# A selective scan beside a mixture of experts: a reordered prologue, one unit pattern, and a half-width last chunk

## The chip, the cores and the metric

The kernel runs on one core of a Trainium2 chip. The metric is device microseconds of one launch, as the median of a few executions. One more execution was taken with the hardware profiler; all durations of single instructions come from that.

## The reference

For 2 batches of 512 tokens with 256 features, all fp32, the layer norm `xn` of `x` feeds two branches, and the result is `x` plus both:

```python
# scan branch
x_dbl = einsum('bld,kd->blk', xn, W_xproj)            # 64 + 16 + 16 columns
delta = softplus(einsum('blr,dr->bld', x_dbl[..., :64], W_dt) + b_dt)
h = exp(delta * A) * h + delta * Bmat * xn            # step over l, 16 states per feature
y = sum_n(h * Cmat) + D * xn
# expert branch: 8 experts of 176 units, top 2 of the softmax, and a shared expert of 704
C = top-2 router weights, zero for the other experts
moe = sum_e C[:, e] * (silu(xn @ Wg[e]) * (xn @ Wu[e])) @ Wd[e]
shared = sigmoid(xn @ Wsg) * ((silu(xn @ Sg) * (xn @ Su)) @ Sd)
out = x + y + moe + shared
```

## The kernel before

Tokens lie on the free axis (512 of a batch) for everything but the normalisation. The 704 + 8 x 176 hidden units are cut into 17 chunks of 128 (`m`), each mixed from the shared expert and all eight experts by one of two patterns, so a chunk has a fixed row of gate weights per token (`cb`, made by `replicate`, `turn_gates`, `gates`). A step `k` is a chunk for one batch; 34 steps go in the order of the list `FFN`. A chunk's weights come in one DMA (`load_w`, four slots); ScalarE rounds them to their high part (`high_w`), GpSimd subtracts to get the low part (`low_w`), and TensorE multiplies in three passes: high by high, high by low, low by high.

The engines each have a hand-written order, and semaphores tie them:

- TensorE, per step: `up(k)` and `gated(k)` (6 matmuls each, L732), `turn_y(s)` (8 transposes, L769, that add the scan's products into the batch's accumulator) and `down(k-1)` (8 matmul instructions, L760, into the same accumulator).
- VectorE, per step: for two halves of the features a scan in place in PSUM (L596) and the product with C, `weigh_h` (L605); then `weigh_up(k)` (L613), the gate weight times `up`, and `silu(k)` (L620). Step `k` scans state `s = k - 2` of 32 (16 states for each batch).
- ScalarE: `decay` (L441), the exponential into the bank that the scan then works in; `tanh(k)` (L452); `high_w` (L409).
- GpSimd: `drive(s)` (L309), u times B; `hidden(k)` (L339); `low_w` (L283); later `skip_mul` and `skip_add` for D times xn.
- SyncE issues the DMAs in order: weights, then per state a row of B and one of C, spread over the partitions (`load_b`, `load_c`).

PSUM has eight banks: two for the decay and the scan, one for `gated` (G), one for `up` (U), two for each batch's accumulator. In the prologue banks are lent to the transposed x, the projection (`PROJ`), the router's columns and softplus' input (`Z`).

In the prologue of before the order is: normalise batch 0, project, softplus and `u`; routing of batch 0 (`route`) behind that; on TensorE `up(0)`, `gated(0)`, then `turn_x(1)` of batch 1, whose normalising GpSimd does (L321). For steps 0 and 1 the `up` result is copied raw by ScalarE (`raw_up`) and weighted by GpSimd (`weigh`), since the gate weights are not there yet. Batch 1 is projected and routed in steps 1 to 4.

## Time and profile before

| | us |
|---|---|
| median of 3 runs (223.75 to 224.33) | 223.78 |
| time of the profiled execution | 224.14 |
| its span, first to last instruction | 221.9 |
| TensorE busy | 203.6 |
| VectorE busy | 191.3 |
| GpSimd busy | 164.9 |
| ScalarE busy | 91.5 |

PE is TensorE's matmuls, PEld its weight loads, DVE VectorE, ACT ScalarE, POOL GpSimd; a name with q is that engine's queue. A start is in us from the first instruction. The ends of matmuls are modelled, so two starts in a row say more than a duration. A line number is one of the kernel before.

### The profile page before, as it was taken

Reading aid. Unit: us, or ns where it says so; the run is one execution under the profiler, and the core shown is the slowest. Engines: PE = TensorE matmul, PEld = TensorE weight load, DVE = VectorE, ACT = ScalarE, POOL = GpSimd, SP = SyncE. Lnnn points to the kernel's source line nnn. Section 1 sums busy time; section 2 is a strip of 40 time slices with the busy share of each in tenths; the row PEclk is TensorE's granted clock in tenths of the full one; section 3 lists DMA queues with packets and bytes.
Section 4 is the critical chain, followed back from the end, with each engine's and each line's share of the span. In section 5 each row is a group of like instructions: output and inputs, shape, how many; then the busy total and the mean of one; then the engine's idle time right before and its main releaser. Section 6 shows DMA issues by size and latency. Waiting matters only on the chain.

```text
span 221.9 us, 3068 instructions
## 1 busy us (share of the span) xinstructions
PE 203.6 (92%) x1014; PEld 164.9 (74%) x1014; DVE 191.3 (86%) x277; ACT 91.5 (41%) x149; POOL 164.9 (74%) x116
## 2 busy tenths in 40 slices
PE   7695869698799899999999999999999999999992
PEld 3243546587688688888888888888888888888871
DVE  2899845899997999999999998999999999999963
ACT  2698317921533353443434343434343434343310
POOL 4249805968667799999999999998896969696520
PEclk9998599999999999999999999999999999999999
DMA  6919003120215447171725344544526164310005
GB/s 199 337 58 251 0 11 95 50 73 22 95 51 173 123 164 252 24 240 49 211 73 190 107 153 109 154 122 139 172 93 192 68 192 133 113 62 3 0 0 189
DMA packets 14589, 26.31 MB, mean 119 GB/s; under 512 B 1645, under 2 KB 4142, under 8 KB 14574
## 3 DMA queue, kind: packets, MB, share of 16 engines
q1 hardware_dynamic: 14302, 25.86, 38.0%
q10 hardware_dynamic: 272, 0.26, 0.3%
q8 instruction: 8, 0.13, 0.3%
q14 instruction: 7, 0.06, 0.1%
HBM read 24.93 MB, written 1.18 MB: 118 GB/s over the span
## 4 chain that ended last, share of the span: by engine, by line
PE 71%; DVE 14%; issue 5%; POOL 4%; DMA 3%; ACT 1%; POOLq 1%; DVEq 0%; SPq 0%
PE ps L732 35%; PE ps L760 22%; PE ps L769 11%; DVE ps L596 4%; PE ps L700 2%; POOL xn L321 2%; DMA xt<-x 1%; DMA w_r<-w 1%; POOL bx L309 1%; DVE hc L605 1%; DVE gate L579 1%; PE ps L691 1%; DVE stats L514 1%; DVE proj L551 1%; DVE rt L530 1%
## 5 line engine op out<-in xcount | busy, mean ns | idle before, releaser
L596 DVE TENSOR_TENSOR_SCAN ps<-ps,bx 128x512 f32<-128x512 f32 x64 | 78.3, 1223 | 1.0 <-POOL bx L309 1.0
L309 POOL TENSOR_TENSOR bx<-u,bb 128x1024 f32<-128x1024 f32 x31 | 74.4, 2400 | 0.0
L441 ACT ACTIVATE ps<-delta,A 128x512 f32<-128x512 f32 x64 | 44.1, 689 | 65.4 <-DVE hc L605 65.4
L760 PE MATMUL ps<-w_r,hid 128*128 128x256 f32 x272 | 64.6, 380 | 2.4 <-POOL hid L339 2.4
L339 POOL TENSOR_TENSOR hid<-ag,qs 128x512 f32<-128x512 f32 x34 | 44.1, 1296 | 27.5 <-DVE ag L620 27.2
L732 PE MATMUL ps<-xh,wg_h 128*128 128x512 f32 x136 | 60.5, 445 | 0.6 <-DVE qs L613 0.6
L760 PEld LDWEIGHTS ps<-w_r,hid 128*128 128x128 f32 x272 | 49.0, 190 | 9.1 <-issue 3.8
L732 PE MATMUL ps<-xh,wg_l 128*128 128x512 f32 x136 | 53.8, 396 | 0.0
L732 PE MATMUL ps<-xl,wg_h 128*128 128x512 f32 x136 | 53.5, 393 | 0.0
L605 DVE TENSOR_TENSOR hc<-ps,cc 128x512 f32<-128x512 f32 x64 | 44.2, 691 | 2.2
L452 ACT ACTIVATE th<-ps 128x512 f32<-128x512 f32 x34 | 20.3, 597 | 40.1 <-PE ps L732 40.1
L769 PE MATMUL ps<-con,hc 128*128 128x128 f32 x256 | 33.7, 273 | 2.0 <-DVE hc L605 2.0
L620 DVE SCALAR_TENSOR_TENSOR ag<-th,ps 128x512 f32<-128x512 f32 x34 | 23.3, 686 | 13.5 <-ACT th L452 13.5
L769 PEld LDWEIGHTS ps<-con,hc 128*128 128x128 f32 x256 | 29.8, 140 | 6.6 <-DVE hc L605 2.6
L732 PEld LDWEIGHTS ps<-xh,wg_h 128*128 128x128 f32 x136 | 25.9, 190 | 6.4 <-issue 1.5
L732 PEld LDWEIGHTS ps<-xh,wg_l 128*128 128x128 f32 x136 | 25.8, 190 | 5.8
L732 PEld LDWEIGHTS ps<-xl,wg_h 128*128 128x128 f32 x136 | 25.9, 191 | 5.5 <-issue 0.5
L283 POOL TENSOR_TENSOR wg_l<-w_r,wg_h 128x512 fp32r<-128x512 f32 x17 | 21.8, 1282 | 10.8 <-ACT wg_h L409 10.8
L613 DVE TENSOR_TENSOR qs<-ps,cb 128x512 f32<-128x512 f32 x32 | 21.8, 681 | 2.6 <-POOL hid L339 2.6
L409 ACT ACTIVATE wg_h<-w_r 128x512 fp32r<-128x512 f32 x17 | 10.4, 618 | 1.7 <-DMA w_r<-w 1.7
L328 POOL TENSOR_TENSOR qs<-qs,cb 128x512 f32<-128x512 f32 x2 | 2.6, 1279 | 8.8 <-ACT cb L430 8.8
L691 PE MATMUL ps<-con,xn 128*128 128x128 f32 x16 | 3.4, 330 | 5.0 <-POOL xn L321 3.1
(72 smaller groups left out, 110.6 us busy)
## 6 DMA issues: line engine op xcount, KB each, us to landing
bb<-rows SPq DMA_DIRECT2D x32, 256.0 KB, 3.9
cc<-rows SPq DMA_DIRECT2D x32, 256.0 KB, 3.7
w_r<-w SPq DMA_DIRECT2D x17, 384.0 KB, 3.1
out<-xt SPq DMA_DIRECT2D x4, 256.0 KB, 2.2
xt<-x SPq DMA_DIRECT2D x1, 512.0 KB, 5.5
xt<-x ACTq DMA_DIRECT2D x1, 256.0 KB, 3.6
xt<-x SPq DMA_DIRECT2D x1, 256.0 KB, 3.3
dsk<-dskip SPq DMA_DIRECT2D x1, 128.0 KB, 6.6
```

The source lines that it names most:

```text
L283: pool.tensor_tensor(wg_l[:, s, :], w_r[:, s, 0:2 * KC * P], wg_h[:, s, :].bitcast(F32), ALU.subtract)\
L309: pool.tensor_tensor(bx[:, s % 2, :, :], u[:, :, tokens(b)], bs[:, None, :].to_broadcast([P, KC, L]), ALU.mult).then_inc(bx_ready, KC)
L339: pool.tensor_tensor(hid[:, k % 2, :], ag[:, k % 2, :], qs[:, k % 2, :], ALU.mult).then_inc(hid_ready, 1)
L441: act.activation(ps[:, DA + kc, :], delta[:, kc, tokens(b)], ACT.Exp, scale=A[:, kc * N + n:kc * N + n + 1]).then_inc(dA_ready, 1)
L452: act.activation(th[:, k % 2, :], ps[:, G, :], ACT.Tanh, scale=0.5).then_inc(th_ready, 1)
L596: dve.tensor_tensor_scan(ps[:, DA + kc, :], ps[:, DA + kc, :], bx[:, s % 2, kc, :], 0.0, ALU.mult, ALU.add).then_inc(scanned, 1)
L605: dve.tensor_tensor(hc[:, s % 2, kc, :], ps[:, DA + kc, :], cc[:, s % 3, :], ALU.mult)\
L613: dve.tensor_tensor(qs[:, k % 2, :], ps[:, U, :], cb[:, pattern(m), b, :], ALU.mult)\
L620: dve.scalar_tensor_tensor(ag[:, k % 2, :], th[:, k % 2, :], 1.0, ps[:, G, :], ALU.add, ALU.mult)\
L732: last = pe.matmul(ps[:, bank, :], gate_up(wt, m, which, kc), xs[:, kc, tokens(b)], start=kc == 0 and k == 0, stop=kc == KC - 1 and k == 2)
L760: last = pe.matmul(acc(b)[:, j, :], hid[:, k % 2, j * P:(j + 1) * P], w_r[:, m % WS, 2 * KC * P:], start=first and j % 2 == 0, stop=True, ...
L769: last = pe.matmul(acc(b)[:, j, kc * P:(kc + 1) * P], hc[:, s % 2, kc, j * P:(j + 1) * P], ident, is_transpose=True, start=False, stop=Tru ...
```

## The change

- One unit pattern: 16 chunks of 40 shared units and 11 of each expert, and a 17th with the 64 remaining shared units, gate and up side by side in one group of 6 matmuls. That chunk's gate weights are copied to the upper partitions by DMA (`spread_shared`).
- Order of steps: the first 7 chunks for batch 0, the same for batch 1, chunks 7 to 14 by turns, then 15 and 16 for each batch. Seven weight slots instead of four.
- The scan runs one step behind the chunk instead of two, and `down(k-1)` comes ahead of `turn_y(k-1)`.
- Routing is rewritten as `logits` and `choose`, with PSUM as scratch, and comes ahead of `make_delta`; `high_w(1)` comes ahead of the table load, and GpSimd waits for `nm_ready` between `low_w(1)` and `low_w(2)`.
- Steps 1 and 3 use the two banks of batch 1's accumulator for `gated` and `up`. `raw_up` and `weigh` are gone.
- Batch 1: ScalarE normalises, TensorE turns x after step 4, projects in step 5; routing in steps 6 and 7; softplus on ScalarE in steps 7 and 8 (`take_z`, `soft_exp_both`, `soft_log_both`), the rest on GpSimd in steps 10 to 15.
- The end: `finish(0)` takes the place of a scan in the last step, `hidden_last` is on VectorE, the first half of `finish(1)` waits for half of `down`, and the last store is issued by ScalarE.

```diff
+SHARED, EACH = 40, 11
+FULL = 16
+CHUNKS = FULL + 1
+HALF = 64
+WS = 7
...
+FFN = [(m, b) for b in range(NB) for m in range(WS)] + [(m, b) for m in range(WS, FULL - 1) for b in range(NB)]
+FFN += [(m, b) for b in range(NB) for m in (FULL - 1, FULL)]
...
+def whole(k):
+    return FFN[k][0] < FULL
...
+        def banks(k):
+            return (ACC + 2, ACC + 3) if k in (1, 3) else (G, U)
+
+        def gate_rows(k):
+            return ps[:, banks(k)[0], :] if whole(k) else ps[0:HALF, U, :]
+
+        def up_rows(k):
+            return ps[:, banks(k)[1], :] if whole(k) else ps[HALF:P, U, :]
+
+        def units(t, k):
+            return t[:, k % 2, :] if whole(k) else t[0:HALF, k % 2, :]
...
+        def routing(b):
+            scratch = ps[:, PROJ[b], :]
+            differ = scratch[:, 0:TB * E * E].rearrange("p (t a b) -> p t a b", t=TB, a=E)
+            beats = scratch[:, TB * E * E:].rearrange("p (t a b) -> p t a b", t=TB, a=E)
+            rank = scratch[:, 0:TB * E].rearrange("p (t a) -> p t a", t=TB)
+            chosen = scratch[:, 2 * TB * E:3 * TB * E].rearrange("p (t a) -> p t a", t=TB)
+            return differ, beats, rank, chosen
...
+            def spread_shared(b):
+                sp.wait_ge(cb_ready, b + 1)
+                sp.dma_start(cbs[HALF:HALF + SHARED, b, :], cb[0:SHARED, b, :]).then_inc(cbs_in, 16)
+                sp.dma_start(cbs[HALF + SHARED:P, b, :], cb[0:HALF - SHARED, b, :]).then_inc(cbs_in, 16)
...
+            for m in range(1, 4):
+                load_w(m)
+            save_rows(0)
+            load_b(0)
+            load_c(0)
+            load_b(1)
+            load_w(4)
...
+            for m in range(5, WS):
...
+                s = k - 1
+                if s + 3 < S:
...
+                if k == 8:
+                    save_rows(1)
+                if k == 9:
+                    for b in range(NB):
+                        spread_shared(b)
...
+                r = rep[:, b, :, :]
+                pool.tensor_copy(r[:, :, 0:SHARED], rsum[:, t, 1:2].to_broadcast([P, TB, SHARED]))
+                pool.tensor_copy(r[:, :, SHARED:P].rearrange("p t (e f) -> p t e f", e=E),
+                                 gate[:, t, :, None].to_broadcast([P, TB, E, EACH])).then_inc(rep_ready, 1)
...
+            def add_delta(kc):
+                pool.wait_ge(soft_ready, KC + 1)
+                pool.wait_ge(z_out, KC)
...
+            def make_u(kc):
+                pool.wait_ge(delta_ready, KC + kc + 1)
+                pool.wait_ge(xnT_act, NB)
+                pool.tensor_tensor(u[half(1, kc)], delta[half(1, kc)], xnT[half(1, kc)], ALU.mult).then_inc(u_ready, 1)
...
-            pool.memset(rep[:, :, :, :, :], 0.0).then_inc(rep_zero, 1)
-            for m in range(3):
-                low_w(m)
-            normalise(1)
+            pool.memset(eg[:, :, SM:SM + 1], 1.0)
+            pool.memset(eg[:, :, SM + 1:], 0.0).then_inc(eg_set, 1)
+            low_w(0)
+            low_w(1)
+            pool.wait_ge(nm_ready, NB)
+            low_w(2)
+            replicate(0)
             drive_first()
-            replicate(0)
-            weigh(0)
             hidden(0)
-            drive(1)
-            weigh(1)
-            hidden(1)
-            low_w(3)
...
+            for k in range(1, NF - 1):
+                if k == 7:
+                    replicate(1)
+                if k < S:
+                    drive(k)
+                for m in range(3, CHUNKS):
+                    if (m == k + 2 if m < WS else k == first_k(m) - 2):
                         low_w(m)
-                if k == 3:
-                    replicate(1)
+                if k in (10, 11):
+                    add_delta(k - 10)
+                if k in (13, 15):
+                    make_u((k - 13) // 2)
                 hidden(k)
-                if k >= 8 and k % 2 == 0 and k < 24:
-                    i = (k - 8) // 4
-                    if k % 4 == 0:
-                        pool.wait_ge(xnT_ps, NB)
+                if 17 <= k <= 31 and k % 2:
+                    i = (k - 17) // 4
+                    if k % 4 == 1:
                         skip_mul(i)
...
+            def take_z(kc):
+                act.wait_ge(z_ps, KC + kc + 1)
+                if kc == 0:
+                    act.wait_ge(delta_ready, KC)
+                act.activation(soft[:, kc, :], ps[:, Z[1] + kc, :], ACT.Abs).then_inc(act_chain, 1)
+                act.activation(delta[half(1, kc)], ps[:, Z[1] + kc, :], ACT.Relu).then_inc(z_out, 1)
...
             root(1)
+            high_w(1)
             act.preload_act_table_set("natural_log_exp_and_others")
...
-            high_w(1)
+            act.wait_ge(A_exp, 1)
+            act.activation(A[:, :], A[:, :], ACT.Copy, scale=-1.0).then_inc(A_ready, 1)
...
-                soft_log(0, kc)
+            soft_abs(0)
+            soft_exp(0)
             router_exp(0)
-            raw_up(0)
+            soft_log(0)
+            soft_abs(1)
+            soft_exp(1)
+            soft_log(1)
             decay(0, 0)
+            act.preload_act_table_set("exp_and_others")
+            gates(0)
             tanh(0)
             decay(0, 1)
-            turned_x(1)
-            raw_up(1)
-            high_x(1)
-            tanh(1)
-            gates(0)
             high_w(3)
...
+            normalise(TB, TB + 2)
+            for k in range(1, NF):
+                if k < S:
+                    decay(k, 0)
+                if k == 7:
+                    gates(1)
+                for m in range(WS, CHUNKS):
                     if first_k(m) - 2 == k:
                         high_w(m)
                 tanh(k)
+                if k == 1:
+                    normalise(TB + 2, NT)
                 if k == 4:
-                    gates(1)
-                if s + 1 < S:
-                    decay(s + 1, 1)
-                if k == 2:
+                    turned_x(1)
+                if k == 7:
+                    take_z(0)
+                if k < S:
+                    decay(k, 1)
+                if k < 4:
+                    high_w(k + 3)
+                if k == 4:
+                    high_x(1)
+                if k == 5:
+                    copy_proj()
+                if k == 6:
                     router_exp(1)
-                    for kc in range(KC):
-                        soft_abs(1, kc)
-                    for kc in range(KC):
-                        soft_exp(1, kc)
-                    for kc in range(KC):
-                        soft_log(1, kc)
+                if k == 7:
+                    take_z(1)
+                if k == 8:
+                    soft_exp_both()
+                    soft_log_both()
+                    act.preload_act_table_set("exp_and_others")
+            act.wait_ge(y_final, 2 * NB)
+            act.dma_start(out.rearrange("(t p) d -> p t d", p=P)[:, NT - 2:, :], xt[:, NT - 2:, :])\
+               .then_inc(stored, 16)
...
-                link(dve.tensor_scalar(rt[:, t], rt[:, t], -0.5, 1.5, ALU.mult, ALU.add))
-                link(dve.tensor_tensor(rs[:, t], rs[:, t], rt[:, t], ALU.mult))
+                link(dve.scalar_tensor_tensor(rt[:, t], rt[:, t], -0.5, rs[:, t], ALU.mult, ALU.mult))
+                link(dve.scalar_tensor_tensor(rs[:, t], rs[:, t], 1.5, rt[:, t], ALU.mult, ALU.add))
...
             def logits(b):
                 t = tiles(b)
+                differ, beats, rank, chosen = routing(b)
                 dve.wait_ge(sm_ps, b + 1)
-                small = ps[:, PROJ[b], :].rearrange("p (t c) -> p t c", t=TB)[:, :, ROW_G:ROW_B]
...
+                small = ps[:, SMALL[b], :].rearrange("p (t c) -> p t c", t=TB)[:, :, ROW_G:ROW_B]
+                dve.tensor_reduce(rmx[:, t], small[:, :, 0:E], AX.X, ALU.max)
+                link(dve.tensor_copy(sm[:, t, :], small[:, :, 0:E]))
+                dve.tensor_scalar(lg[:, t, E], small[:, :, E], -1.0, 80.0, ALU.mult, ALU.min)
+                dve.tensor_tensor(lg[:, t, 0:E], small[:, :, 0:E], rmx[:, t, None].to_broadcast([P, TB, E]),
+                                  ALU.subtract).then_inc(lg_ready, 1)
+                link(dve.tensor_tensor(differ, small[:, :, None, 0:E].to_broadcast([P, TB, E, E]),
+                                       sm[:, t, :, None].to_broadcast([P, TB, E, E]), ALU.subtract))
+                link(dve.tensor_tensor(beats, differ, above[:, None, :, :].to_broadcast([P, TB, E, E]), ALU.is_gt))
+                link(dve.tensor_reduce(rank, beats, AX.X, ALU.add))
+
+            def choose(b):
                 t = tiles(b)
+                differ, beats, rank, chosen = routing(b)
                 dve.wait_ge(eg_ready, b + 1)
...
+                link(dve.tensor_reduce(rsum[:, t, :], eg[:, t, :].rearrange("p t (a e) -> p t a e", a=2), AX.X, ALU.add))
+                dve.reciprocal(rsum[:, t, :], rsum[:, t, :])
+                link(dve.scalar_tensor_tensor(chosen, rank, float(TOPK), eg[:, t, 0:E], ALU.is_lt, ALU.mult))
+                dve.tensor_tensor(gate[:, t, :], chosen, rsum[:, t, 0:1].to_broadcast([P, TB, E]), ALU.mult)\
+                   .then_inc(gate_ready, 1)
...
+            def hidden_last(k):
+                dve.wait_ge(ag_ready, k + 1)
+                dve.wait_ge(q_ready, k + 1)
+                dve.wait_ge(down_done, k - 1)
+                dve.tensor_tensor(units(hid, k), units(ag, k), units(qs, k), ALU.mult).then_inc(hid_last, 1)
...
                 for k in range(2):
+                    if last == NF - 1 and k == 0:
+                        dve.wait_ge(down_half, 1)
+                    else:
+                        dve.wait_ge(down_done, last + 1)
...
             roots(1)
-            dve.wait_ge(A_exp, 1)
-            dve.tensor_scalar(A[:, :], A[:, :], -1.0, None, ALU.mult).then_inc(A_ready, 1)
             logits(0)
+            choose(0)
             for kc in range(KC):
-                make_delta(0, kc)
-                make_u(0, kc)
-            route(0)
+                make_delta(kc)
+                make_u(kc)
+            weigh_up(0)
             silu(0)
-            turned_x(1)
-            for k in range(RAW, NF):
-                s = k - LEAD
-                scan(s, 0)
-                weigh_h(s, 0)
-                if k == 2:
-                    silu(1)
-                    copy_proj(1)
-                scan(s, 1)
-                weigh_h(s, 1)
-                if k == 2:
-                    logits(1)
+            for k in range(1, NF):
+                s = k - 1
+                if s < S:
                     for kc in range(KC):
-                        low_x(1, kc)
-                if k == 3:
-                    route(1)
+                        scan(s, kc)
+                        weigh_h(s, kc)
+                        if k == 5:
+                            low_x(1, kc)
+                else:
+                    finish(0)
                 weigh_up(k)
                 silu(k)
-                if k == 3:
-                    for kc in range(KC):
-                        make_delta(1, kc)
-                if k in (6, 7):
-                    make_u(1, k - 6)
-            for b in range(NB):
-                finish(b)
+                if k == 6:
+                    logits(1)
+                    choose(1)
+            hidden_last(NF - 1)
+            finish(1)
...
             def turn_gates(b):
-                pe.wait_ge(delta_ready, KC * (b + 1))
-                if b == 0:
...
+                pe.wait_ge(rep_ready, b + 1)
+                for j in range(TB):
+                    last = pe.transpose(ps[:, SMALL[b], j * P:(j + 1) * P], rep[:, b, j, :], ident)
+                last.then_inc(gate_ps, 1)
...
-                if 0 < k <= RAW:
-                    pe.wait_ge(us_ready, k)
-                elif k:
-                    pe.wait_ge(q_ready, k - RAW)
-                project(m, b, 1).then_inc(u_done, 1)
+                if k in (2, 3):
+                    pe.wait_ge(q_ready, k - 1)
+                elif k == 4:
+                    pe.wait_ge(q_ready, 3)
+                elif k > 4:
+                    pe.wait_ge(q_ready, k)
+                    if not whole(k - 1):
+                        pe.wait_ge(ag_ready, k)
...
                 for j in range(TB):
-                    last = pe.matmul(acc(b)[:, j, :], hid[:, k % 2, j * P:(j + 1) * P], w_r[:, m % WS, 2 * KC * P:],
+                    if k == NF - 1 and j == 2:
+                        last.then_inc(down_half, 1)
+                    last = pe.matmul(acc(b)[:, j, :], units(hid, k)[:, j * P:(j + 1) * P],
+                                     w_r[0:rows_used, m % WS, 2 * KC * P:],
                                      start=first and j % 2 == 0, stop=True, skip_group_check=True)
                 last.then_inc(down_done, 1)
...
             gated(0)
-            turn_x(1)
             up(1)
-            project_x(1)
+            turn_gates(0)
             gated(1)
-            turn_small(1)
-            up(2)
-            turn_gates(0)
-            gated(2)
-            for kc in range(KC):
-                full_rank(1, kc)
-            down(0)
-            turn_y(0)
-            down(1)
-            for k in range(RAW + 1, NF):
-                s = k - LEAD
+            for k in range(2, 5):
                 up(k)
                 gated(k)
-                if k == RAW + 2:
+                down(k - 2)
+                turn_y(k - 2)
+            turn_x(1)
+            down(3)
+            turn_y(3)
+            for k in range(5, NF):
+                up(k)
+                if whole(k):
+                    gated(k)
+                if k == 6:
+                    turn_small(1)
+                if k == 7:
                     turn_gates(1)
-                turn_y(s)
+                    full_rank(1, 0)
                 down(k - 1)
+                if k - 1 < S:
+                    turn_y(k - 1)
+                if k == 5:
+                    project_x(1)
+                if k == 7:
+                    full_rank(1, 1)
             down(NF - 1)
...
+    side_by_side = np.concatenate([gu[FULL, :, 0, :, :HALF], gu[FULL, :, 1, :, :HALF]], axis=2)
```

## Rows read from the trace of the kernel before

**Rows 1.** The page, busy time by engine and the clock in 40 slices.
```profile
PE 203.6 (92%) x1014; PEld 164.9 (74%) x1014; DVE 191.3 (86%) x277; ACT 91.5 (41%) x149; POOL 164.9 (74%) x116
...
PEclk9998599999999999999999999999999999999999
```

**Rows 2.** The chain of waits in order of time: start, length, what.
```profile
22.80 0.69 PE ps L691 x2
23.49 2.56 PE ps L732 x6
...
202.24 0.87 PE ps L769 x8
203.11 1.73 PE ps L760 x8
204.84 2.75 PE ps L732 x12
```

**Rows 3.** Windows: length, busy time by engine (instructions), clock, DMA; 23 steps.
```profile
86.87:209.84 122.97, 122.97 (x647) 105.86 (x645) 113.77 (x139) 49.13 (x80) 105.91 (x65) 1.00 0.40 120
```

**Rows 4.** Timeline of TensorE: start, length, instruction.
```profile
14.95 0.80 PE L732 MATMUL ps<-xh,wg_h 128*128 128x512 f32 x1
...
34.22 1.06 PE L725 MATMUL ps<-con,rep 128*128 128x128 f32 x8
...
36.51 1.88 PE L708 MATMUL ps<-proj,wdt_s 65*128 65x512 f32 x4
...
209.84 0.58 PE L732 MATMUL ps<-xh,wg_h 128*128 128x512 f32 x1
```

**Rows 5.** Timeline of VectorE, in four places.
```profile
13.94 1.13 DVE L529 TENSOR_TENSOR rt<-rt,ve 128x4 f32<-128x4 f32 x1
15.10 1.22 DVE L530 TENSOR_SCALAR rt<-rt 128x4 f32<-128x4 f32 x1
...
16.55 0.16 DVE L532 SCALAR_TENSOR_TENSOR nm<-mv,rs 128x4 f32<-128x4 f32 x1
...
46.04 2.09 DVE L579 COPY gate<-rsum 128x4 f32<-128x4 f32 x1
...
48.26 0.42 DVE L584 TENSOR_TENSOR beats<-pr 128x256 f32<-128x256 f32 x1
...
57.91 1.23 DVE L596 TENSOR_TENSOR_SCAN ps<-ps,bx 128x512 f32<-128x512 f32 x1
...
61.64 0.68 DVE L613 TENSOR_TENSOR qs<-ps,cb 128x512 f32<-128x512 f32 x1
```

**Rows 6.** Timeline of GpSimd from 13.74 us.
```profile
13.74 2.56 POOL L283 TENSOR_TENSOR wg_l<-w_r,wg_h 128x512 fp32r<-128x512 f32 x2 [3.01 <-ACT wg_h L409]
```

**Rows 7.** Groups by line: busy us, mean ns, then idle before and its releaser.
```profile
L309 POOL TENSOR_TENSOR bx<-u,bb 128x1024 f32<-128x1024 f32 x31 | 74.4, 2400 | 0.0
L441 ACT ACTIVATE ps<-delta,A 128x512 f32<-128x512 f32 x64 | 44.1, 689 | 65.4 <-DVE hc L605 65.4
...
L339 POOL TENSOR_TENSOR hid<-ag,qs 128x512 f32<-128x512 f32 x34 | 44.1, 1296 | 27.5 <-DVE ag L620 27.2
...
L283 POOL TENSOR_TENSOR wg_l<-w_r,wg_h 128x512 fp32r<-128x512 f32 x17 | 21.8, 1282 | 10.8 <-ACT wg_h L409 10.8
L452 ACT ACTIVATE th<-ps 128x512 f32<-128x512 f32 x34 | 20.3, 597 | 40.1 <-PE ps L732 40.1
```

**Rows 8.** Timeline of ScalarE, `root(1)` and the load before the first tanh.
```profile
11.40 0.21 ACT L388 ACTIVATE sd<-ve 128x4 f32<-128x4 f32 x1 [0.23 <-DVE ve L522]
...
19.25 1.28 ACT L452 ACT_TABLE_LOAD   x1
20.55 0.60 ACT L452 ACTIVATE th<-ps 128x512 f32<-128x512 f32 x1
```

**Rows 9.** Timeline of all engines at the end.
```profile
215.78 1.97 PE L760 MATMUL ps<-w_r,hid 128*128 128x256 f32 x8 [0.24 <-POOL hid L339]
...
217.88 1.28 DVE L629 TENSOR_TENSOR xt<-xt,ps 128x512 f32<-128x512 f32 x2 [0.93 <-PE ps L760]
```

More of the change, by code:

```diff
@@ L59, in last_k, with gated_by @@
     return max(k for k, (c, b) in enumerate(FFN) if c == m)
+def gated_by(k):
+    return sum(whole(i) for i in range(k + 1))
 DA, G, U, ACC = 0, 2, 3, 4
@@ L831 @@
     down = np.concatenate([f(L0_ffn_Sd), f(L0_ffn_Wd).reshape(E * FE, H), zero.T], axis=0)
-    left = [list(range(FS))] + [list(range(FS + e * FE, FS + (e + 1) * FE)) for e in range(E)]
     order = np.full((CHUNKS, P), empty)
-    for m in range(CHUNKS):
-        shared, low, high = PATTERNS[pattern(m)]
-        at = 0
-        for owner, size in enumerate([shared] + [low] * 4 + [high] * 4):
-            taken, left[owner] = left[owner][:size], left[owner][size:]
-            order[m, at:at + len(taken)] = taken
-            at += size
-    assert not any(left)
-    gu = np.stack([gate, up])[:, :, order].reshape(2, KC, P, CHUNKS, P).transpose(3, 2, 0, 1, 4)
+    for m in range(FULL):
+        order[m, :SHARED] = SHARED * m + np.arange(SHARED)
+        order[m, SHARED:] = (FS + FE * np.arange(E)[:, None] + EACH * m + np.arange(EACH)).reshape(-1)
+    order[FULL, :HALF] = SHARED * FULL + np.arange(HALF)
+    gu = np.stack([gate, up])[:, :, order].reshape(2, KC, P, CHUNKS, P).transpose(3, 2, 0, 1, 4).copy()
+    side_by_side = np.concatenate([gu[FULL, :, 0, :, :HALF], gu[FULL, :, 1, :, :HALF]], axis=2)
+    gu[FULL, :, 0], gu[FULL, :, 1] = side_by_side, 0.0
     gu = gu.reshape(CHUNKS, P, 2 * KC * P)
+    bound = np.tril(np.full((E, E), -np.finfo(np.float32).tiny), -1)
     consts = np.concatenate([np.eye(P, dtype=np.float32),
-                             np.tile(np.tril(np.ones((E, E), np.float32), -1).reshape(1, E * E), (P, 1)),
+                             np.tile(bound.reshape(1, E * E), (P, 1)),
                              np.arange(P)[:, None] == R], axis=1).astype(np.float32)
```

303 lines of the change are left out of this document (131 added, 172 removed).

## The prediction

> **What bounds the kernel now.** I read the page first: TensorE is busy 92% of the span and VectorE 86%, and the clock row is full but for its fifth slice, which was granted half [rows 1]. Such shares are means over stages, so the chain of waits in order of time comes next [rows 2]. In the middle it is TensorE alone, step after step. A step there has twelve gate and up matmuls in 2.75 us, `turn_y`'s eight transposes in 0.87 and `down`'s eight matmuls in 1.73, 5.35 in all. The window of 23 such steps agrees: 122.97 us, TensorE without a gap, VectorE 113.77 and GpSimd 105.91 [rows 3], which is 5.347 us a step on TensorE, 4.95 on VectorE and 4.60 on GpSimd. Twelve matmuls and two small groups can't go below 5.35, so nothing that leaves that work alone gains there.
>
> The loss is ahead of it. By the timeline of TensorE `up(0)` starts at 14.95 and `up(33)` at 209.84 [rows 4]; the window of 23 steps begins with `up(10)` at 86.87 [rows 3], so `up(9)` was a step earlier, at 81.52. Nine steps at 5.35 are 48.1, yet 66.6 go by: 18.5 lost or spent on batch 1's projection and routing. Part of it ran at half clock: the chain shows six matmuls in 2.56 us at 23.49 against 1.37 later [rows 2]. At the other end 12.06 us pass from `up(33)` to the end of the span at 221.9.
>
> **Part 1, the routing ahead of softplus.** `roots(1)` has six tiny operations about 0.2 us apart. Its third and fourth took 1.13 and 1.22 us [rows 5], each ending as one of the two `low_w` subtractions ended that GpSimd ran from 13.74 to 16.30 [rows 6]; the last one started at 16.55. The change moves `high_w(1)` ahead of a table load, to where ScalarE was through with `root(1)`, at 11.61 [rows 8], so `low_w(1)` runs 12.3 to 13.6, and `low_w(2)` waits for `nm_ready`. Then `roots(1)` ends at 14.7, 2.0 sooner. `logits(0)` and `choose(0)` are eleven operations: three of 256 elements at 0.42 (as the one at 48.26 [rows 5]), eight small ones at about 0.2: 3.0 us with their links, so the gates are ready at 17.7. They work on PSUM scratch, which before doesn't show. The bounds: 0 extra, since scans and `hc` products read PSUM beside GpSimd at unvarying 3.73 us a step [rows 5]; or the 2.09 that a copy of 4 elements took behind GpSimd [rows 5]. I take 0, as the operands are like the scan's.
>
> The softplus chain, now behind: `make_delta(0)` ends at 18.35, the first `decay` at 19.05 (0.689 [rows 7]), and then comes a table load, that was there too. It took 1.28 us, and the tanh behind it started 0.02 later [rows 8]; so 20.35. The Trainium skill, "ScalarE: Activation LUTs", section "What ACT_TABLE_LOAD costs", puts a drain of about 1.38 us beside the load, 2.66 in all; by it the sum below would be 1.4 to 3.0 larger. `gates(0)` (0.60, as tanh) ends at 20.95; `turn_gates(0)` was through at about 20.1. `weigh_up(0)` and `silu(0)` follow at 0.6 each, and the first scan starts at 22.3.
>
> **Part 2, the early steps.** Chunks 1 and 3 use the second pair of banks, so `up(1)` and `gated(1)` follow at once and TensorE runs through from 14.95; the raw copy of `up` (`raw_up`, ScalarE) and `weigh` (GpSimd, 1.3 us twice) fall away. In before the next chunk stood behind eight transposes that waited for GpSimd's normalising, the last pair until 22.8 [rows 2]. ScalarE now does that in idle time (four operations of about 0.6, an estimate from tanh's 0.597 at twice the width [rows 7]; it is 41% busy [rows 1]). Each early step costs VectorE 4.95, TensorE 5.35, and GpSimd `drive`, `low_w` and `hidden`, 2.40 + 1.28 + 1.30 = 4.98 [rows 7]. I walked steps 1 to 8 in order:
> - Steps 1 to 4: VectorE 22.3, 27.25, 32.2, 37.15. `up(2)` starts at 21.7 (behind `weigh_up(0)`, 0.45 idle), `up(3)` at 27.35 (behind `low_w(3)`, 0.3 idle), `up(4)` at 32.65. With `turn_x(1)` (0.8) and a short wait for the products of step 4, `up(5)` is at 41.6.
> - Step 5: VectorE 42.1, with two `low_x` (1.25). `project_x(1)` waits for them until 47.15 (0.1 idle after 0.5 in `turn_y`) and takes 1.75 (four fp32 matmuls, as `full_rank` in 1.88 with its tail [rows 4]). `up(6)` at 48.9.
> - Step 6: `turn_small(1)`, 0.36; `up(7)` at 54.6. VectorE ends `silu(6)` at 53.3, then routes batch 1 in 3.0, until 56.25; GpSimd has replicated the gates by 57.0 (two copies, 0.75 together, an estimate).
> - Step 7: `gated(7)` ends at 57.35, so `turn_gates(1)` finds its input. It is 4 transposes where 8 took 1.06 [rows 4], 0.45; `full_rank(1)` 1.75. `up(8)` at 62.1, `up(9)` at **67.45**.
>
> TensorE's own work from `up(0)` adds up to 66.25, so 1.2 of waiting is left: that is the lower bound. The gain here is 81.52 - 67.45 = **14.1**. Softplus of batch 1 moves to steps 7 and 8 on ScalarE (four of 0.6; two of double width, 1.1 as an estimate from twice tanh's 0.6 [rows 7]; two loads of 1.28 [rows 8]: 7.2 us beside some 2.6 a step). It makes `silu(9)` about 0.5 late; `gated(10)` needs that only 1.5 us later. If that cover were gone it would cost 0.5. The final additions and `u` go to GpSimd at steps 10 to 15, which has 0.75 a step left, and is wanted only by step 16.
>
> **Part 3, the middle.** `down` now goes ahead of `turn_y`, on products of one step earlier. The stream is the same 5.35, and the products are ready some 1.9 us before the transposes, so they don't wait. A changed handover could cost up to 0.1 either way per step, 0 to 2.3; I take 0, as both groups stood end to end in the chain [rows 2]. From `up(9)` to `up(31)` are 22 steps, 117.6, so 185.1. Step 31 is the half chunk: six matmuls (1.37) fewer; VectorE's `silu(31)` ends at 189.0, and `up(32)` starts at 189.1, `up(33)` at 194.4. The gain is **1.4**. The half chunk on partitions 64 to 127 is not shown by before: between the full operation (0.6) and one more hand-off of 0.2. Four small copies (`spread_shared`) are issued at step 9, 24 steps early. The pattern with one set of gates drops a transpose group and a cast per batch, all counted above.
>
> **Part 4, the end.** Before, `down(33)` started at 215.78 and the second addition pair at 217.88 [rows 9], behind a full gated chunk and two scans on VectorE. Now the last step has no scan, one group of six matmuls, `finish(0)` early, and the product on VectorE instead of GpSimd (0.7 for 1.3). `up(33)` ends at 195.8; 0.2 to the release, tanh 0.6, `silu` 0.7, the product 0.7: `down(33)` starts at 198.05. Before, 6.12 us lie between that start and the end of the span; the first half of the addition now goes beside the second half of `down`, 0.6 less. The span ends at 203.6. From `up(33)` that is 9.2 instead of 12.06: **2.9**.
>
> **The sum.** 14.1 + 1.4 + 2.9 = 18.4 off the profiled execution, whose time is 224.14 (2.24 outside its span), gives 205.7; the median of the runs is 0.36 lower, so 205.4. Hand-offs of 0.05 to 0.1 in eight early steps are not in the walk: I add 0.6 and predict **206.0**.
>
> **Rivals.**
> - *Batch 1's routing still blocks* (13%). If the tiny operations in step 6 wait behind GpSimd's `drive`, as the 2.09 and 1.13 did [rows 5], step 7 is late by up to 3.2 and `weigh_up(7)` with it: 209.2. For it speaks that the operations are many; against it that each has a PSUM operand.
> - *The steady step grows* (12%). Skips and `low_w` now alternate from step 17 to 31, so each GpSimd step there is 4.97 to 5.0 of 5.35; a late `hid` or a handover of 0.15 us on 23 steps would give 209.5. For it: VectorE has 0.4 a step left, no more. Against: the slack of `hid` is over 1.5 us in every step.
> - *Each table load holds ScalarE about twice as long* (5%). A second 1.28 [rows 8] makes the gates of step 0 late by 1.3; two of them make `silu(9)` 0.5 + 2.6 late, of which 1.5 is slack, so 1.6: 208.9. Against it: tanh began 0.02 after its load. It is the rule of the Trainium skill, "ScalarE: Activation LUTs", that part 1 names; the trace disagrees with it so far.
> - *Half clock* (3%), the one that ends slower. A wait on TensorE in steps 1 to 6 drops it to the 1.2 GHz level as it did in the fifth slice [rows 1], after TensorE had stood behind those transposes until 22.8 [rows 2]. At that level a step costs up to 5.35 more; the gain of 18.4 is gone from 3.4 such steps on, and five would give 233. Against it: the longest wait I find is 0.5 us.
> - *The half chunk doesn't save* (5%), if the shifted partitions or the wait for both products hold `up(32)`: 207.5.
>
> **How the numbers follow.** The forecast itself has 62%, from 204.2 (no waiting on TensorE, 66.25) to 208. With the routing, the growing step, the drains and the half chunk the range is **204.2 to 210**; what lies outside it is about 2 in 10, the half clock and the rivals' far ends among it. A measurement here can tell about 0.3% (0.7 us). Only the half clock, or several things that I don't see, ends slower: faster 0.96, same 0.01, slower 0.03.
>
> **What the profile after would show.** `up(9)` near 67.5 to 68.5, full clock in every slice from the third on, no operation of `logits` or `choose` over 0.5 us, first scan near 22.3; 5.35 us between `up(k)` in the middle with TensorE first in the chain; about 9 us from `up(33)` to the end. The prediction is wrong if `up(9)` is beyond 71, or if the steps from 9 to 30 are not 5.35.

## The result, and the profile after

The changed kernel takes 207.36 us (median of four runs, 207.28 to 207.41) where the kernel before takes 223.97 in the same comparison (223.75 to 224.33): a ratio of 0.926, 95% interval 0.924 to 0.927, or 16.6 us less. The prediction was 206.0, with a range of 204.2 to 210. The profiled execution took 207.37, with a span of 205.2.

The page, to set beside [rows 1]: busy time by engine, and the clock.

```profile
PE 197.4 (96%) x994; PEld 160.4 (78%) x994; DVE 181.9 (89%) x265; ACT 93.6 (46%) x151; POOL 155.4 (76%) x106
...
PEclk9999999999999999999999999999999999999999
```

TensorE is busy 6.2 us less and idle 10.5 less, and the half-clock slice is gone. Most of it lies in the early steps. The windows from `up(0)` to `up(9)`, before and after (columns as in [rows 3]), and the longest entry of the list of TensorE's waits before (total, times, longest):

```profile
14.95:81.52 66.57, 56.56 (x266) 43.59 (x265) 56.49 (x92) 31.76 (x52) 47.50 (x41) 0.95 0.31 94
```
```profile
14.88:67.28 52.40, 52.22 (x267) 42.55 (x265) 50.30 (x78) 32.07 (x54) 40.11 (x28) 1.00 0.40 131
```
```profile
PE ps L691 <- POOL xn L321: 3.1, 3, 1.3
```

With one matmul of difference in the records TensorE is idle 0.2 us there instead of 10.0 (by its modelled ends), and busy 4.3 less at a clock of 1.00 instead of 0.95. The waits for GpSimd's normalising are gone from its list, as are those of this stretch for `hid`, `proj` and `hc` (2.4, 2.1 and 2.0 in the whole of before).

The timeline of VectorE, where batch 0's routing now stands, and the last `make_u`.

```profile
14.06 0.17 DVE L598 SCALAR_TENSOR_TENSOR rt<-rt,rs 128x4 f32<-128x4 f32 x1
...
15.10 0.42 DVE L642 TENSOR_TENSOR ps<-ps,sm 128x256 f32<-128x256 f32 x1
...
17.07 0.19 DVE L654 TENSOR_TENSOR gate<-ps,rsum 128x32 f32<-128x32 f32 x1
...
19.24 1.35 DVE L630 TENSOR_TENSOR u<-delta,xnT 128x512 f32<-128x512 f32 x1
...
22.03 1.23 DVE L660 TENSOR_TENSOR_SCAN ps<-ps,bx 128x512 f32<-128x512 f32 x1
```

No operation of `roots(1)` takes over 0.17, where two took 1.13 and 1.22 [rows 5]; the gates are ready at 17.26, and the first scan starts at 22.03. `make_u` took 1.35 (its twin 0.71) beside GpSimd's `drive_first`; the second half of `drive_first` waited 0.63 for it (until 20.68), but neither the first scan nor TensorE did.

The timeline of ScalarE around the second table load, and of TensorE at the starts of `up(2)`, `up(6)`, `up(9)` and `up(33)`, to set beside [rows 8] and [rows 4].

```profile
18.61 1.28 ACT L529 ACT_TABLE_LOAD   x1
20.12 0.60 ACT L482 ACTIVATE cb<-ps 128x512 f32<-128x512 f32 x1 [0.23 <-PE ps L797]
...
67.13 1.28 ACT L473 ACT_TABLE_LOAD   x1
68.43 1.06 ACT L473 ACTIVATE soft<-soft 128x1024 f32<-128x1024 f32 x1
69.51 1.28 ACT L565 ACT_TABLE_LOAD   x1
70.80 0.69 ACT L495 ACTIVATE ps<-delta,A 128x512 f32<-128x512 f32 x1
```
```profile
21.66 0.47 PE L803 MATMUL ps<-xh,wg_h 128*128 128x512 f32 x1 [0.18 <-DVE qs L683]
...
48.22 0.80 PE L803 MATMUL ps<-xh,wg_h 128*128 128x512 f32 x1
...
67.28 0.47 PE L803 MATMUL ps<-xh,wg_h 128*128 128x512 f32 x1
...
195.98 0.48 PE L803 MATMUL ps<-xh,wg_h 128*128 128x512 f32 x1
```

The walk of the early steps came out within 0.2 us at `up(2)`, forecast at 21.7, and at `up(9)`, forecast at 67.45; `up(6)`, forecast at 48.9, started 0.7 sooner, and `up(8)` (61.56, forecast 62.1) 0.5. The end of the span lies 9.2 us behind `up(33)`, as forecast.

What differs is the middle. Its windows, 21 steps from `up(9)` to `up(30)` (columns as in [rows 3]), and one of these steps on TensorE:

```profile
67.28:180.54 113.26, 113.26 (x592) 96.56 (x590) 103.69 (x127) 48.22 (x76) 100.28 (x63) 1.00 0.43 138
```
```profile
121.21 0.48 PE L803 MATMUL ps<-xh,wg_h 128*128 128x512 f32 x1
121.53 0.39 PE L803 MATMUL ps<-xl,wg_h 128*128 128x512 f32 x1
...
123.86 0.40 PE L803 MATMUL ps<-xh,wg_l 128*128 128x512 f32 x1
124.09 1.89 PE L847 MATMUL ps<-w_r,hid 128*128 128x256 f32 x8
125.81 1.04 PE L857 MATMUL ps<-con,hc 128*128 128x128 f32 x8
126.61 0.48 PE L803 MATMUL ps<-xh,wg_h 128*128 128x512 f32 x1
```

113.26 / 21 is 5.393 us a step instead of 5.347, still TensorE without a gap and at full clock. `down` and `turn_y` together take what they took: from the twelfth of these matmuls to the second of the next step are 3.07 us here (123.86 to 126.93) and before (121.64 to 124.71). It is the twelve gate and up matmuls: from the second to the twelfth start there are ten spacings in 2.33 us, 0.233 each; over the middle the mean is 0.2323. In the same place of the kernel before they are 0.228:

```profile
119.36 0.40 PE L732 MATMUL ps<-xl,wg_h 128*128 128x512 f32 x1
...
121.64 0.40 PE L732 MATMUL ps<-xh,wg_l 128*128 128x512 f32 x1
```

The last steps on TensorE:

```profile
190.24 0.48 PE L803 MATMUL ps<-xh,wg_h 128*128 128x512 f32 x1
...
193.21 1.99 PE L847 MATMUL ps<-w_r,hid 64*128 64x256 f32 x8
195.13 1.09 PE L857 MATMUL ps<-con,hc 128*128 128x128 f32 x8
...
199.94 1.96 PE L847 MATMUL ps<-w_r,hid 64*128 64x256 f32 x8 [0.58 <-DVE hid L696]
```

The half chunk's `down`, over 64 rows, has 1.92 us to the next group where a full one has 1.72, and the `turn_y` behind it 0.85 where others have 0.80.

### The profile page after: what moved, and what is told of

Same layout as the page of the kernel before. It is cut to its first block, busy times and chain, and to the rows that moved or that the text cites. A ratio compares the mean times of both kernels' runs of the same rounds, so it can differ in the third digit from the quotient of the medians.

```text
span 205.2 us, 3016 instructions
## 1 busy us (share of the span) xinstructions
PE 197.4 (96%) x994; PEld 160.4 (78%) x994; DVE 181.9 (89%) x265; ACT 93.6 (46%) x151; POOL 155.4 (76%) x106
## 4 chain that ended last, share of the span: by engine, by line
PE 92%; DVE 4%; DMA 2%; issue 1%; ACT 0%; DVEq 0%
PE ps L803 45%; PE ps L847 28%; PE ps L857 14%; PE ps L784 2%; PE ps L774 2%; DMA xt<-x 2%; PE ps L763 1%; DVE stats L582 1%; DVE qs L683 1%; PE ps L797 0%; DVE proj L620 0%; PE ps L790 0%; DVE xnT L610 0%; DVE hid L696 0%; DVE xt L708 0%
## 5 line engine op out<-in xcount | busy, mean ns | idle before, releaser
L847 PE MATMUL ps<-w_r,hid 128*128 128x256 f32 (+1 forms) x272 | 64.4, 379 | 0.6 <-DVE hid L696 0.6
L356 POOL TENSOR_TENSOR hid<-ag,qs 128x512 f32<-128x512 f32 (+1 forms) x33 | 42.2, 1280 | 25.8 <-DVE ag L689 25.5
L847 PEld LDWEIGHTS ps<-w_r,hid 128*128 128x128 f32 (+1 forms) x272 | 51.2, 189 | 9.8 <-issue 1.8
L803 PE MATMUL ps<-xh,wg_h 128*128 128x512 f32 x132 | 56.1, 425 | 0.3 <-DVE qs L683 0.2
L505 ACT ACTIVATE th<-ps 128x512 f32<-128x512 f32 (+1 forms) x34 | 20.2, 594 | 34.0 <-PE ps L803 33.8
L689 DVE SCALAR_TENSOR_TENSOR ag<-th,ps 128x512 f32<-128x512 f32 (+1 forms) x34 | 23.3, 685 | 9.4 <-ACT th L505 9.4
L323 POOL TENSOR_TENSOR wg_l<-w_r,wg_h 128x512 fp32r<-128x512 f32 (+1 forms) x17 | 21.2, 1249 | 10.8 <-ACT wg_h L441 9.5
L441 ACT ACTIVATE wg_h<-w_r 128x512 fp32r<-128x512 f32 (+1 forms) x17 | 10.3, 606 | 0.0
L863 PE MATMUL ps<-warm 128*128 128x512 bf16 x22 | 6.7, 456 | 1.3 <-POOL warm L382 1.3
L582 DVE BATCH_NORM_STATS2 stats<-xt 128x6 f32<-128x256 f32 x8 | 3.0, 418 | 4.0 <-DMA xt<-x 4.0
```

Of the source, the lines that this page charges most:

```text
L323: pool.tensor_tensor(wg_l[:, s, 0:n], w_r[:, s, 0:n], wg_h[:, s, 0:n].bitcast(F32), ALU.subtract)\
L356: pool.tensor_tensor(units(hid, k), units(ag, k), units(qs, k), ALU.mult).then_inc(hid_ready, 1)
L505: act.activation(units(th, k), gate_rows(k), ACT.Tanh, scale=0.5).then_inc(th_ready, 1)
L689: dve.scalar_tensor_tensor(units(ag, k), units(th, k), 1.0, gate_rows(k), ALU.add, ALU.mult)\
L803: last = pe.matmul(ps[:, bank, :], gate_up(wt, m, part * KC + kc), xs[:, kc, tokens(b)], start=kc == 0 and k == 0, stop=kc == KC - 1 and k ...
L847: last = pe.matmul(acc(b)[:, j, :], units(hid, k)[:, j * P:(j + 1) * P], w_r[0:rows_used, m % WS, 2 * KC * P:], start=first and j % 2 == 0 ...
```

## The experiments

Each is one edit of the changed kernel. Times are compared with its 207.36; the start of `up(0)` alone differs by up to 0.65 us between profiled runs (14.65 to 15.30), so a difference of some tenths says less than a spacing or a stretch of the trace.

**What sets the spacing of the matmuls.** First suspects: the order of the groups, and the boundary at which the weights begin.

`swap`:
```
-                down(k - 1)
-                if k - 1 < S:
-                    turn_y(k - 1)
+                if 8 < k - 1 < S:
+                    turn_y(k - 1)
+                down(k - 1)
+                if k - 1 < 9:
+                    turn_y(k - 1)
```

> From the tenth step on, turn_y goes ahead of down again, as in the kernel before; nothing else changes. The changed kernel takes 207.4 us, and its steady step is 5.39 us instead of the 5.35 that I had predicted, because its twelve gate and up matmuls start 0.2323 us apart instead of 0.228. Theory A, the order of the two groups ahead of the matmuls sets their spacing: they go back to 0.228, the step to 5.347, and the time falls by 23 x 0.046 = 1.0 us, to 206.3. Theory B, the spacing was set by something present from the first chunk on (it is 0.233 there already, at 14.9 us): spacing and step stay, 207.4 within 0.2. A loss would mean that the products hc, needed 1.7 us earlier, are now late in each step.

208.56 us (208.42 to 208.64). The spacing stayed 0.2323, the step 5.39: theory A is out. The 1.2 us are, but for 0.1, two waits that the changed kernel's order had removed. `up(11)` comes 5.88 behind `up(10)` instead of 5.39, at the changeover, and near the end `turn_y(30)` waits 0.7 for its products. TensorE's list of waits (total, times, longest):

```profile
PE ps L857 <- DVE hc L669: 1.1, 2, 0.7
```

`align64` and `pad20` (with 8 for 3):
```
+        sb("pad", [P, 3])
         bb = sb("bb", [P, 3, L])
```

> Twelve unused bytes are put ahead of the B and C buffers, so that the weights (wg_h, wg_l, w_r) and the hidden products begin at a multiple of 64 bytes in each partition; in the changed kernel they begin 52 bytes beyond one, in the kernel before 20 bytes beyond one. Theory B1, the place of the weights in SBUF sets the spacing of the matmuls: it leaves 0.2323 for 0.228 or less, 1.0 us or more off 207.4, at most 206.4. Theory A, the order of the groups: spacing 0.2323 and 207.4 within 0.2.

> Thirty-two unused bytes at the same place, so that the weights begin 20 bytes beyond a multiple of 64, as in the kernel before. Theory B1, the place of the weights: spacing 0.228, step 5.347, 206.3 us. Theory A, the order, and every theory without the address: 0.2323 and 207.4 within 0.2. If the run with aligned weights is faster and this one not, the boundary counts and not the value of before.

207.51 (207.48 to 207.57) and 207.6 (207.51 to 207.69); spacing 0.2335 in both, a little wider and not narrower. Theory B1 is out.

`shift` has `[P, 2616]` in that place; `weights_first` allocates `w_r`, `wg_h` and `wg_l` ahead of `xt`; `x_last` allocates `xh` and `xl` behind `wg_l`.

> 10464 unused bytes ahead of the B and C buffers, so that these buffers, bx, hc, th, ag, qs, hid and w_r begin at the very addresses of the kernel before; the rounded weights wg_h and wg_l move by as much. Theory B2, the spacing of the gate and up matmuls (0.2323 us, the kernel before 0.228) comes from where buffers lie in SBUF relative to each other: it changes by 0.002 or more. Rival, the address doesn't matter at all, as two small shifts suggest: 0.2325 within 0.001, and 207.4 us within 0.3.

> The three weight buffers are laid at the start of SBUF, ahead of x; everything else moves up by 50 KB. Theory B2, the place in SBUF in the large: the spacing leaves 0.2325 by 0.002 or more in either direction, 0.5 us or more in the time. Rival, no address matters: 0.2325 within 0.001, 207.4 within 0.3.

> The two rounded halves of the input (xh, xl) are laid behind the weights, at the end of SBUF; the weights and all buffers between move down by 16 KB. The kernel with the three weight buffers first ran at a spacing of 0.227 and 206.2 us. Theory P, it is the place of weights against x (weights below x in SBUF): 0.227 again, 206.2. Theory Q, it is the weights' own place, far from the buffers that the other engines use: 0.230 or more, 206.9 to 207.5.

The windows of the same 21 steps in `shift`, `weights_first` and `x_last`:

```profile
67.42:180.12 112.70, 112.70 (x591) 96.52 (x590) 103.69 (x127) 48.15 (x76) 100.42 (x63) 1.00 0.45 139
```
```profile
67.31:179.45 112.14, 112.14 (x591) 96.58 (x590) 103.69 (x127) 48.20 (x76) 100.40 (x63) 1.00 0.46 139
```
```profile
67.00:179.28 112.28, 112.28 (x592) 96.55 (x590) 103.68 (x127) 48.15 (x76) 100.41 (x63) 1.00 0.44 139
```

5.367, 5.340 and 5.347 us a step, spacings of 0.2307, 0.227 and 0.2285, with the same instructions, order and clock, and VectorE's time equal to 0.01 us. The times are 206.91 and 206.17 (one run each) and 206.05 (205.96 to 206.12, four runs). The chip is not the cause: `full_down`, run on the chip of `shift` and `weights_first`, and `full_chunk`, run on that of `x_last`, keep the changed kernel's layout and its spacing of 0.232. So the place of buffers in SBUF moves the spacing: B2 holds, and the 1.0 us that the middle lacked comes back whole when two or three allocations are moved. Theory Q, the weights' own place far from the other engines' buffers, falls with `x_last`. Theory P, weights below the input, fits both runs roughly but not the kernel before, where they lie above it and the steady spacing is 0.228. What of the place it is stays open. `shift` gives `w_r` and the eight buffers ahead of it the addresses of before and gets back 0.026 of the 0.046 us a step, no more. And it is not the place alone: in the kernel before, with one layout, the matmuls of the groups between 28 and 36 us stood 0.2325 apart and those from 64 us on 0.228, and in `shift` those of the groups at 15 and 27 us stood 0.227 apart and those of the middle 0.231.

**The routing's room.** `room`:
```
             root(1)
-            high_w(1)
             act.preload_act_table_set("natural_log_exp_and_others")
...
             act.activation(A[:, :], A[:, :], ACT.Copy, scale=-1.0).then_inc(A_ready, 1)
+            high_w(1)
...
             low_w(1)
-            pool.wait_ge(nm_ready, NB)
             low_w(2)
```

> The room made for roots(1) is taken back: ScalarE rounds w(1) behind the first table load and the two operations on A again, and GpSimd doesn't wait for nm ahead of the third low_w. Theory: roots(1) meets low_w(1) and low_w(2) between 13.7 and 16.3 us again, two of its operations take over 1 us, it ends near 16.7 instead of 14.6, and the routing, the softplus and the first scan come 2.1 us later (24.1 instead of 22.0). VectorE sets the pace of the early steps, so most of it stays: 1.0 to 2.1 us more at the end, 208.4 to 209.5. Rival, TensorE's walk has slack for it: within 0.3 of 207.4 although roots(1) stalls.

209.08 us (209.04 to 209.12), 1.7 more. VectorE's timeline, then GpSimd's:

```profile
13.87 0.16 DVE L596 TENSOR_TENSOR rt<-rt,ve 128x4 f32<-128x4 f32 x1
14.06 1.15 DVE L597 SCALAR_TENSOR_TENSOR rt<-rt,rs 128x4 f32<-128x4 f32 x1
15.25 1.22 DVE L598 SCALAR_TENSOR_TENSOR rs<-rs,rt 128x4 f32<-128x4 f32 x1
```
```profile
13.92 2.53 POOL L323 TENSOR_TENSOR wg_l<-w_r,wg_h 128x512 fp32r<-128x512 f32 x2 [2.95 <-ACT wg_h L440]
```

Two operations on four elements again last until a `low_w` ends. The first scan starts at 23.78 instead of 22.03, `up(9)` at 69.03 instead of 67.28: TensorE has no slack to take it up in. The Trainium skill, "SBUF — State Buffer", section "Who interferes with whom", says that a VectorE instruction with two inputs in SBUF contends with a GpSimd instruction that reads SBUF, and one with at most one such input does not, outside its two-port modes. The trace agrees: the stalled ones have two, and in the changed kernel `logits`' 256-element operations (0.42 and 0.43), with an operand in PSUM, ran unhindered beside `low_w(2)` from 14.70. Two operations with a single input in SBUF were long in the kernel before, 1.22 and 2.09 [rows 5]; whether they ran in such a mode no run here shows.

**The second pair of banks.** `one_pair`:
```
-            return (ACC + 2, ACC + 3) if k in (1, 3) else (G, U)
+            return (G, U)
...
-                if k in (2, 3):
-                    pe.wait_ge(q_ready, k - 1)
-                elif k == 4:
-                    pe.wait_ge(q_ready, 3)
-                elif k > 4:
+                if k > 0:
                     pe.wait_ge(q_ready, k)
...
-            up(1)
             turn_gates(0)
+            up(1)
             gated(1)
```
`gated` has the same for `ag_ready`.

> Chunks 1 and 3 use the same pair of banks as all others, so up(k) waits for the weighing of chunk k-1 from the start; turn_gates(0) goes ahead of up(1), which now needs it. Theory: up(1) waits until weigh_up(0) is through at 21.5 instead of starting at 17.6; TensorE stands 3.9 us and then runs behind VectorE's pace with at most 1.2 us of former waits to take it up in: 2.7 to 3.9 more, 210.1 to 211.3. Rival of the prediction, half clock: the wait of some 3 us lets the clock fall to its lower level, as in the kernel before at 23 to 25 us; every six matmuls at that level cost 1.2 more, so 212 and beyond. Rival, the second pair is worth nothing since VectorE sets the pace of the early steps: within 0.5 of 207.4.

212.8 us (212.01 to 213.63), 5.4 more, beyond the theory's range. The clock by slices, and TensorE's timeline:

```profile
PEclk9999969999999999999999999999999999999999
```
```profile
21.58 0.47 PE L803 MATMUL ps<-xh,wg_h 128*128 128x512 f32 x1 [2.66 <-DVE qs L683]
...
26.50 0.47 PE L803 MATMUL ps<-xh,wg_h 128*128 128x512 f32 x1 [1.88 <-DVE qs L683]
...
27.37 0.63 PE L803 MATMUL ps<-xh,wg_h 128*128 128x512 f32 x1
27.80 0.63 PE L803 MATMUL ps<-xl,wg_h 128*128 128x512 f32 x1
...
30.36 0.49 PE L803 MATMUL ps<-xl,wg_h 128*128 128x512 f32 x1
```

Both theories are in it. The two waits add up to 4.54 us, and behind the second the matmuls stand 0.43 apart from 27.37 to 30.36, where the granted clock is 0.50, the 1.2 GHz level: seven spacings that cost 0.2 more each, 1.4. Behind the first wait the twelve matmuls from 21.58 on stand 0.233 apart, at full clock. `up(4)` starts at 38.83 instead of 32.56, 6.3 late, and this profiled execution ends 6.3 late (213.63). Two of the four runs took 212.0; they have no profile, so whether the wait or the low clock was shorter in them is not known.

**The half chunk and the end.** `full_chunk` makes `whole(k)` always true and every chunk's matmuls full; the last chunk has 40 shared units and zeros, so the kernel leaves out 24 shared units.

> The last chunk is treated as a full one: up and gate in groups of six matmuls each, full height in tanh, silu, weighing and down. It carries 40 shared units and a row set of the experts that is wrong, so 24 of the shared units are left out of the result. Theory, from the changed kernel's trace: step 31 takes 5.39 instead of 4.31, down(31) and turn_y lose the 0.3 of the half height, and the last gate group adds 1.39 to the chain at the end: 1.1 - 0.3 + 1.4 = 2.2 more, 209.6. Rival of the prediction, the half chunk doesn't save, or only at the end: 207.9 to 208.8.

209.49 us (209.42 to 209.5), 2.1 more. Step 31 is 5.39 where the half chunk's is 4.31, the next 5.40:

```profile
185.95 0.48 PE L804 MATMUL ps<-xh,wg_h 128*128 128x512 f32 x1
...
191.34 0.48 PE L804 MATMUL ps<-xh,wg_h 128*128 128x512 f32 x1
```

`full_down` takes `w_r[:, ...]` and `hid[:, k % 2, ...]` in place of the first `rows_used` rows.

> The two down groups of the half chunk run over all 128 rows (the lower weights are zero, the hidden rows left from an earlier step, so the sums are unchanged). Theory: a change between 64 and 128 rows costs TensorE 0.15 to 0.2 us each time (down(31) took 1.92 instead of 1.73, turn_y behind it 0.85 to 0.95 instead of 0.80 until the next group), both ahead of up(33), so 0.3 less: 207.05. Rival, the gap comes from the wait for the hidden product: no change, 207.4 within 0.1.

206.9 us (206.79 to 207.01), 0.46 less, of which the profiled run shows 0.23 as an earlier `up(0)` (14.65); the half chunk's `down` on TensorE:

```profile
192.90 1.89 PE L846 MATMUL ps<-w_r,hid 128*128 128x256 f32 x8
194.62 1.04 PE L856 MATMUL ps<-con,hc 128*128 128x128 f32 x8
195.42 0.47 PE L803 MATMUL ps<-xh,wg_h 128*128 128x512 f32 x1
```

It takes 1.72, `turn_y` 0.80, and `up(33)` follows `up(31)` by 9.71 (185.71 to 195.42) instead of 10.05: 0.34 is the edit's own. Behind `up(33)` nothing is gained (9.3 to the end in both). Sixty-four rows are no faster than 128: inside the group over 64 rows the starts stand 0.218 apart (193.53 to 194.40), over 128 rows (in `full_down`, from 192.90 on) 0.215. What costs is the change of height: 0.09 ahead of the group, 0.20 in it, 0.05 behind.

`late_y`:
```
+                if k == NF - 1:
+                    turn_y(k - 2)
                 down(k - 1)
-                if k - 1 < S:
+                if k - 1 < S - 1:
                     turn_y(k - 1)
```

> turn_y of the last scan goes from behind the first half-height down to behind the last up group. Theory: in the changed kernel the last up group is held by nothing but TensorE's own order (it starts at 195.98, right behind that turn_y, which took 0.85 to 1.1), and the hidden product ends the chain, so up(33), its tanh, silu and product come 0.85 sooner; turn_y then fills the 0.58 in which TensorE waits for the product, and down(33) starts some 0.7 sooner: 206.7. Rival, down(33) is held by TensorE's sum of work, or turn_y behind up(33) stretches at the change of height: gain under 0.3.

206.88 us (206.72 to 207.05), 0.48 less, between the theory's 0.7 and the rival's 0.3:

```profile
195.40 0.50 PE L803 MATMUL ps<-xh,wg_h 128*128 128x512 f32 x1
...
196.90 1.03 PE L857 MATMUL ps<-con,hc 128*128 128x128 f32 x8
197.77 3.81 PE L847 MATMUL ps<-w_r,hid 128*128 128x256 f32 x16
```

From `up(32)` to `up(33)` are 4.89 us instead of 5.74, the forecast 0.85. But now the last sixteen matmuls of `down` run without a gap: TensorE's own work sets the end, so only 0.57 is left from `up(32)` to the end (14.39 us instead of 14.96).

**Together.** `best` has `weights_first`, `full_down` and `late_y`.

> Three edits together: the weight buffers first in SBUF, down of the half chunk over all 128 rows, turn_y of the last scan behind the last up group. If they add up: 1.2 + 0.45 + 0.5 off 207.4, 205.2. If the last two fight for the same 0.6 us of waiting at the end (TensorE then has no wait left there, only less work): 205.4 to 205.7. The rival, that the gain of the order in SBUF was chance of one run: 206.4 or more.

204.6 us (204.53 to 204.75), 2.8 less than the changed kernel and 0.914 of the kernel before (0.912 to 0.916). That is 0.6 below the forecast sum. The middle is that of `weights_first` (112.14 us for the 21 steps, 66.91 to 179.05). From `up(32)` to the end of the span are 13.8 us (188.70 to 202.5), where the changed kernel has 15.0, `late_y` alone 14.4 and `full_down` alone 14.7, so the two edits at the end don't fight; together they gain more (1.2) than their sum (0.85).

## Why the prediction was right, and where it was off

*Part 1, the routing* was right by its mechanism: `roots(1)` doesn't stall (ends 14.6, forecast 14.7), `logits` and `choose` have no operation over 0.43, and taking the room back costs 1.7 us. The value 0 taken for operations on PSUM beside GpSimd was the right end, as far as `logits` goes: beside `choose` GpSimd stood still (15.99 to 17.33), waiting for the gates. One link was named wrongly: the gates of step 0 came at 20.12 not because of the table load, which ended at 19.89, but because `turn_gates(0)` stands behind `up(1)` on TensorE; 0.2 us either way.

*Part 2, the early steps* was right: 14.1 us were forecast, and `up(9)` moved from 81.52 to 67.28, 14.2. That it came out so close is in part luck. The 0.6 added for hand-offs has no counterpart; of the 1.2 of waiting in the walk some 0.7 are found (an estimate from the starts on TensorE), and nine steps of matmuls at the wider spacing, some 0.4 that the walk did not have, make up for most of the 0.5 that is missing. The one experiment on its main term shows that the second pair of banks carries 5.4 of it, 1.4 through the clock in the profiled run; `room` shows that part 1 carries 1.7. The rest of this gain, above all that TensorE no longer waits for batch 1's normalising, is read from the two traces and wasn't tried by itself.

*Part 3, the middle*, is the step that failed: "the stream is the same 5.35". It measured 5.393, and by the prediction's own sign ("if the steps from 9 to 30 are not 5.35") this part was wrong. Its first paragraph took 5.35 for what twelve matmuls and two small groups can't go below; `weights_first` ran them in 5.340. The order change costs nothing, as forecast, and even spares 1.2 of waits at its edges (`swap`). But the same twelve matmuls take 0.046 us more a step, 1.0 over 22 steps. `weights_first` and `x_last` give it back by the place of buffers in SBUF alone. That it was the change's new layout that took it is the likely reading; it is not shown, since `shift` brings back little more than half of it. The rival "the steady step grows" came true in kind, at 0.046 us a step where it had 0.15, but from another cause than it named, GpSimd's load or the handover: the trace has TensorE waiting for neither.

*The half chunk* was mis-sized. From `up(31)` to `up(33)` 9.3 us were forecast and 10.05 measured: 0.3 of it is VectorE, whose `silu(31)` ended 4.17 behind `up(31)` (at 190.10) and not 3.9, so that TensorE, free 4.0 behind it, waited; 0.3 is the change of height, which `full_down` gives back. With the faster matmuls of `weights_first` and `x_last` step 31 is still 4.31, which fits that VectorE sets it. The term was taken without a row for matmuls over 64 rows.

*Part 4, the end*, was right in its sum, 9.2 us from `up(33)`, by two errors that cancel: `down(33)` starts 3.96 behind `up(33)` and not 3.65, 0.1 of it in the group of six matmuls and the rest in hand-offs, and the span ends 5.3 behind that and not 5.55. No experiment takes `finish(0)`, `hidden_last` or the half wait back.

*The sum.* From the forecast span of 203.6 to the measured 205.2 are 1.6: -0.2 early, +1.0 in the middle, +0.75 at the half chunk. The 0.6 set aside for hand-offs covers a part, by luck, and the 0.36 that the median was to lie below the profiled run was not there: 1.36 us above 206.0.

*The rivals.* Routing that blocks: batch 1's, from 52.85 to 55.5, met no stall. But it did not meet `drive` either: GpSimd had only `hidden(6)` beside it (53.01 to 54.28) and then stood waiting for the gates, so the rival's case was not put to the test. Table loads that hold ScalarE twice as long: each took 1.28, and where the next operation waited for nothing else, it started 0.02 or less behind it, so the drain that the Trainium skill names ("ScalarE: Activation LUTs", section "What ACT_TABLE_LOAD costs") isn't seen here; `silu(9)` was late without making TensorE wait. Half clock: not in this kernel, but `one_pair` shows that two waits of 2.7 and 1.9 us, 3.0 us of matmuls between them, were enough to bring it on. The half chunk: it saves 2.1 us (`full_chunk`).

## What to carry to other kernels

A gap on TensorE where it bounds the kernel is paid at its own length and can be paid again through the clock behind it (here behind the second of two gaps, not behind the first), so a second pair of buffers for the first steps can be worth more than the wait that it removes. Once an engine runs without a gap, look at the spacing of its instructions beside that of the kernel before: here the place of the buffers alone moved the spacing of the gate and up matmuls by 2%. Halving the rows of the `down` matmuls saved nothing here; halving the number of gate and up matmuls did.

## What was not expected of the hardware

The spacing of matmuls of 512 columns in fp32r ran, in the middle of the kernel, from 0.227 to 0.2335 us by the place of buffers in SBUF alone: shifts of 12 and 32 bytes moved it from 0.2323 to 0.2335, moving whole buffers brought it to 0.227, and the rule behind it was not found. A `down` group over 64 rows took 1.92 us to the next group against 1.72 over 128, with 0.09 more ahead of it and 0.05 in the group behind it.
